# Four attention products in one place in the feed-forward, outputs behind them, and a new order of evictions and layer norm in attention

## What was changed

In `ffn`, the two pairs of attention products (ahead of group 0 and at group 11) become one set of four at group 14, means first and then values; the four output projections move from groups 2, 6, 14, 17 to 16, 19, 22, 25. Two of the four products are evicted by VectorE and two by ScalarE, ahead of its gelu of group 15. VectorE does the transposes and layer norm of that stage first. In attention, the projections of step pair 4 start ahead of the attention products; ScalarE evicts the third column of pairs 0 and 4 one block of exponentials sooner; small instructions ahead of and behind the gelus call the exponential's and the gelu's tables. The layer norm of the super-chunk after next is spread over all four pairs, with its loads moved to match, and the transposed exponentials of step 5 go to `q_fm` instead of `H_rot`.

```diff
--- before.py
+++ after.py
@@ -36,7 +36,7 @@
 RR = 3
 VR = 6
 P_AT = (0, 2)
-FFN_AT = {2: "out20", 6: "out21", 11: "av", 14: "out30", 17: "out31"}
+FFN_AT = {14: "av", 16: "out20", 19: "out21", 22: "out30", 25: "out31"}
 
 
 def bank_table(nsc):
@@ -52,9 +52,6 @@
 
     def ffn(i, first):
         banks[0] = RING
-        if not first:
-            fill(("av", 8 * i - 4), AVB)
-            fill(("av", 8 * i - 3), AVC)
         for g in range(32 + LAG):
             if g < 32:
                 fill(("h", i, g))
@@ -63,8 +60,10 @@
                     fill(("q2", i, rc), S_BANKS[0][rc])
             at = None if first else FFN_AT.get(g)
             if at == "av":
-                fill(("av", 8 * i - 2), AVB)
-                fill(("av", 8 * i - 1), AVC)
+                fill(("av", 8 * i - 4), AVB)
+                fill(("av", 8 * i - 3), AVC)
+                fill(("av", 8 * i - 2))
+                fill(("av", 8 * i - 1))
                 fill(("vm", i))
             elif at:
                 fill(("o", i - 1, int(at[3]), int(at[4])))
@@ -77,16 +76,18 @@
                 fill(("qk", i + 1, 0))
             if n == 0:
                 fill(("vm", 0), AVB)
+            if s == 4:
+                fill(("qk", i + 1, 2 * s))
             if s >= 4:
                 fill(("av", n - 4), AVB)
                 fill(("av", n - 3))
             scores_end(n)
             scores_end(n + 1)
-            if s:
+            if s in (2, 6):
                 fill(("qk", i + 1, 2 * s))
                 fill(("s2", n), AVB)
             fill(("qk", i + 1, 2 * s + 1))
-            if s == 0:
+            if s in (0, 4):
                 fill(("s2", n), AVB)
             fill(("qk", i + 1, 2 * s + 2))
             fill(("qk", i + 1, 2 * s + 3))
@@ -316,7 +317,7 @@
         i, k = n // 8, n % 8 // 2
         if i + 2 >= nsc:
             return 4 * i
-        return 4 * i + (1 + (k == 3) if i else max(0, k - 1))
+        return 4 * i + (1 + k // 2 if i else max(0, k - 1))
 
     def x_tile(t):
         if t < 8 and t % 4 >= 2:
@@ -369,6 +370,8 @@
             return wq[:, 1536 * j:1536 * j + 1536]
         if n % 8 >= 6 and n < last - 2:
             return k_fm[n // 8 % 2][:, 1536 * (n % 2):1536 * (n % 2) + 1536]
+        if n % 8 == 5 and n < last - 8:
+            return q_fm[n // 8 % 2][:, 0:1536]
         return H_rot[:, 0:1536] if n % 2 else AT[:]
 
     def blocks_of(n):
@@ -475,6 +478,8 @@
                     sp.wait_ge(*full_of(("av", n - 4)))
                 elif n % 8 == 0 and n:
                     sp.wait_ge(*full_of(("av", n - 4)))
+                elif n % 8 == 5 and n < last - 8:
+                    sp.wait_ge(*full_of(("s2", n + 2)))
                 elif 2 <= n % 8 < 6 or n >= last - 2:
                     sp.wait_ge(*full_of(("av", n - 2)))
                 sp.wait_ge(d_w, 16 * (turn_at(n) + 1))
@@ -508,11 +513,11 @@
                     store(4 * i - 3)
                     turn(8 * i - 1)
                     load_res(4 * i - 1)
-                    store(4 * i - 2)
-                    load_res(4 * i)
                     turn_xn(i + 1)
                     load_x(4 * i + 8)
                     load_x(4 * i + 9)
+                    store(4 * i - 2)
+                    load_res(4 * i)
                     load_res(4 * i + 1)
                     store(4 * i - 1)
                 else:
@@ -528,9 +533,9 @@
                         load_res(1)
                     elif s == 3:
                         load_res(4 * i + 2)
-                    elif s == (2 if i else 5):
+                    elif s == (1 if i else 5):
                         load_x(4 * i + 10)
-                    elif s == 6:
+                    elif s == (5 if i else 6):
                         load_x(4 * i + 11)
                     elif s == 7:
                         store(4 * i)
@@ -780,6 +785,13 @@
                 av_values(n)
                 av_values(n + 1)
 
+            def av_four(n):
+
+                for j in range(4):
+                    av_means(n + j)
+                for j in range(4):
+                    av_values(n + j)
+
             def project_out(i, cc, half):
                 key = ("o", i, cc, half)
                 out = free_for(pe, key)
@@ -907,8 +919,6 @@
             def ffn(i):
                 for rc in range(2):
                     pe.wait_ge(*read_of(("p", i, rc)))
-                if i:
-                    av_two(8 * i - 4)
                 for g in range(32 + LAG):
                     if g < 32:
                         hidden(i, g)
@@ -916,7 +926,7 @@
                         second_rank(i, g - LAG)
                     at = FFN_AT.get(g) if i else None
                     if at == "av":
-                        av_two(8 * i - 2)
+                        av_four(8 * i - 4)
                         value_means(i)
                     elif at:
                         project_out(i - 1, int(at[3]), int(at[4]))
@@ -994,15 +1004,17 @@
                         qk(i + 1, 0)
                     if n == 0:
                         value_means(0)
+                    if s == 4:
+                        qk(i + 1, 2 * s)
                     if s >= 4:
                         av_two(n - 4)
                     scores(n)
                     scores(n + 1)
-                    if s:
+                    if s in (2, 6):
                         qk(i + 1, 2 * s)
                         scores2(n)
                     qk(i + 1, 2 * s + 1)
-                    if s == 0:
+                    if s in (0, 4):
                         scores2(n)
                     qk(i + 1, 2 * s + 2)
                     qk(i + 1, 2 * s + 3)
@@ -1072,7 +1084,8 @@
                 st = t % 4
                 ve.wait_ge(s_rstd, rstd_count(t))
                 if t >= 8:
-                    ve.wait_ge(p_a2, 8 * (t // 4) - 16 + (0 if t > 8 else 4, 6, 8, 8)[t % 4])
+                    ve.wait_ge(p_a2, 8 * (t // 4) - 16 +
+                               ((0, 4, 8, 8) if t > 11 else (4, 6, 8, 8))[t % 4])
                 if t > 8:
                     ve.wait_ge(v_tx, t - 8)
                 elif t >= 2:
@@ -1295,18 +1308,16 @@
             for i in range(nsc - 1):
                 t, n = 4 * i + 8, 8 * i - 1
                 if i:
+                    blocks(n)
+                    ln_apply(t - 2)
+                    xn_blocks(t - 2)
+                    ln_apply(t - 1)
+                    xn_blocks(t - 1)
                     av_out(n - 3)
                     av_out(n - 2)
-                    blocks(n)
+                    vm_add(i)
                     o_out(i - 1, 2, 0)
-                    ln_apply(t - 2)
-                    xn_blocks(t - 2)
                     o_out(i - 1, 2, 1)
-                    ln_apply(t - 1)
-                    xn_blocks(t - 1)
-                    av_out(n - 1)
-                    av_out(n)
-                    vm_add(i)
                     o_out(i - 1, 3, 0)
                     o_out(i - 1, 3, 1)
                     k_means(i)
@@ -1327,11 +1338,17 @@
                     if i + 2 < nsc:
                         if i == 0 and s < 4:
                             ln_stats(t + s // 2)
-                        elif s == (0 if i else 4):
-                            ln_apply(t)
-                            xn_blocks(t)
-                        elif s == (4 if i else 6):
-                            ln_stats(t + 2)
+                        elif i == 0:
+                            if s == 4:
+                                ln_apply(t)
+                                xn_blocks(t)
+                            else:
+                                ln_stats(t + 2)
+                        elif s in (0, 4):
+                            ln_apply(t + s // 4)
+                            xn_blocks(t + s // 4)
+                        else:
+                            ln_stats(t + 2 + s // 4)
                     if s == 0:
                         inverse(n)
                     inverse2(n)
@@ -1350,12 +1367,12 @@
                         ve.memset(z2[:], 1.0).then_inc(v_bob, 1)
                     if s >= 4:
                         o_out(i, (s - 4) // 2, 0)
-                        if i + 2 < nsc and s == 4:
+                        if i == 0 and s == 4:
                             ln_apply(t + 1)
                             xn_blocks(t + 1)
-                        elif i + 2 < nsc:
+                        elif i == 0:
                             ln_stats(t + 3)
-                        else:
+                        elif i + 2 == nsc:
                             k_sums(nsc - 1, 2 * s - 8, s)
                     if n == last - 2:
                         for j in range(2, 6):
@@ -1440,6 +1457,9 @@
         def _(ac):
             def gelu(i):
                 for g in range(32):
+                    if i and g == 15:
+                        av_out(8 * i - 2)
+                        av_out(8 * i - 1)
                     b = bank[("h", i, g)][0]
                     ac.wait_ge(*full_of(("h", i, g)))
```

(15 more changed lines are left out.)

## The computation

```python
def _chunked_attention(x, wq, bq, wk, bk, wv, bv, wo, bo):    # 16 heads of D = 64, chunks of T = 128
    ...
    s_intra = jnp.einsum('bhctd,bhcsd->bhcts', q, k) * scale
    a_intra = jax.nn.softmax(s_intra, axis=-1)
    intra = jnp.einsum('bhcts,bhcsd->bhctd', a_intra, v)
    k_means = k.mean(axis=3)
    v_means = v.mean(axis=3)
    s_inter = jnp.einsum('bhctd,bhjd->bhctj', q, k_means) * scale
    causal = chunk_pos[:, None] >= chunk_pos[None, :]
    s_inter = jnp.where(causal[None, None, :, None, :], s_inter, -jnp.inf)
    a_inter = jax.nn.softmax(s_inter, axis=-1)
    inter = jnp.einsum('bhctj,bhjd->bhctd', a_inter, v_means)
    out = intra + inter
    out = out.transpose(0, 2, 3, 1, 4).reshape(B, S, E)
    return jnp.einsum('bse,fe->bsf', out, wo) + bo

def _L0_ffn_ref(x, U1, V1, b1, U2, V2, b2):                   # 1024 -> 256 -> 4096 -> 256 -> 1024
    P = jnp.einsum('bsd,dr->bsr', x, U1)
    H = jax.nn.gelu(jnp.einsum('bsr,rf->bsf', P, V1) + b1)
    Q = jnp.einsum('bsf,fr->bsr', H, U2)
    return jnp.einsum('bsr,rd->bsd', Q, V2) + b2

xn = _layernorm(x, axis=-1)
x = x + _chunked_attention(xn, ...) + _L0_ffn_ref(xn, ...)    # x: (8, 8192, 1024) f32
```

## Where the time went without the edit

| | before |
|---|---|
| median of 3 runs | 1667.25 us (1657.81, 1667.25, 1858.78) |
| the profiled execution | 1662.78 us, span of its slowest core 1661.2 us |
| spans of the 8 cores | 1652.1 to 1661.2 us |
| mean granted TensorE clock | 0.998 to 1.000 |
| TensorE (PE) busy | 1595.4 us, 96% |
| VectorE (DVE) busy | 1062.3 us, 64% |
| ScalarE (ACT) busy | 1078.0 us, 65% |
| GpSimd (POOL) busy | 484.0 us, 29% |
| chain that ended last | PE 82%, ACT 7%, DMA 4%, issue 3%, DVE 2% |

### One profiled run, no edit

How to read it: one execution, slowest core, us unless ns; L and a number is a source line. 1 busy time by engine, 2 the same in 40 slices (tenths; PEclk the granted TensorE clock), 3 DMA queues, 4 the chain that set the end, 5 groups by cost and what they waited for, 6 DMA issues and landing times.

```text
span 1661.2 us, 35300 instructions; the slowest of 8 cores (1652.1 to 1661.2 us)
## 1 busy us (share of the span) xinstructions
PE 1595.4 (96%) x10029; PEld 784.0 (47%) x10160; DVE 1062.3 (64%) x1829; ACT 1078.0 (65%) x3272; POOL 484.0 (29%) x346
## 2 busy tenths in 40 slices
PE   6999999999999999999999999999999999999978
PEld 3444444444444444444444444444444454444455
DVE  3367565565756656576675756758576675866883
ACT  5446665666757566575766757667575665767785
POOL 3023142221413224142231423224142241523470
PEclk9999999999999999999999999999999999999999
DMA  9985547354573645646455474545635455362432
GB/s 175 196 190 156 149 121 203 106 145 138 147 198 105 173 110 158 180 112 178 118 157 150 133 193 114 157 117 153 204 103 177 108 156 170 112 192 68 145 123 102
DMA packets 133337, 244.64 MB, mean 147 GB/s; under 512 B 17568, under 2 KB 81056, under 8 KB 130336
## 3 DMA queue, kind: packets, MB, share of 16 engines
q1 hardware_dynamic: 129984, 226.65, 48.0%
q0 software_dynamic: 3168, 15.73, 5.4%
HBM read 158.95 MB, written 96.99 MB: 154 GB/s over the span
## 4 chain that ended last, share of the span: by engine, by line
PE 82%; ACT 7%; DMA 4%; issue 3%; DVE 2%; SPq 1%; DVEq 0%; POOL 0%; ACTq 0%; POOLq 0%
PE B L676 20%; PE B L874 12%; PE B L861 12%; PE B L794 12%; PE B L688 10%; ACT Ex L1478 5%; PE B L801 3%; PE B L650 3%; PE B L766 2%; PE B L720 2%; PE B L753 2%; DMA scr<-TT 1%; ACT L1478 1%; DMA H_rot<-scr 1%; DVE negm L1178 1%
## 5 line engine op out<-in xcount | busy, mean ns | idle before, releaser
L1445 ACT ACTIVATE H_rot<-B,small 128x512 bf16<-128x512 f32 x480 | 326.4, 687 | 200.3 <-PE B L861 200.1
L592 POOL TENSOR_TENSOR Ex<-Ex,rz 128x1024 bf16<-128x1024 bf16 x124 | 235.1, 1896 | 680.4 <-DVE rz L1219 680.3
L1478 ACT ACTIVATE Ex<-B,negm 128x128 bf16<-128x128 f32 x992 | 358.7, 409 | 53.3 <-DVE negm L1178 53.1
L861 PE MATMUL B<-P_fm,V 128*128 128x512 bf16 x916 | 271.1, 379 | 5.2 <-issue 2.2
L874 PE MATMUL B<-H_rot,U 128*128 128x512 bf16 x945 | 274.9, 379 | 0.8
L609 POOL TENSOR_TENSOR out_st<-out_st,bob 128x1024 f32<-128x1024 f32 x63 | 147.9, 2348 | 339.2 <-DMA out_st<-L_attn_hidden_states 333.5
L1478 ACT ACTIVATION_READ_ACCUMULATOR Ex<-B,negm 128x1 f32 x992 | 246.4, 248 | 0.0
L794 PE MATMUL B<-wo,attn 128*128 128x512 bf16 x955 | 225.8, 379 | 2.0 <-ACT wq L1468 1.4
L688 PE MATMUL B<-wv,xn_fm 128*128 128x512 bf16 x901 | 206.9, 379 | 19.5 <-ACT q_fm L1452 15.7
L676 PE MATMUL B<-xn_fm,wq 128*128 128x512 bf16 x960 | 218.6, 379 | 0.0
L676 PE MATMUL B<-xn_fm,wk 128*128 128x512 bf16 x960 | 216.3, 379 | 0.1
(11 more groups left out here) (154 smaller groups left out, 1876.3 us busy)
## 6 DMA issues: line engine op xcount, KB each, us to landing
scr<-TT SPq DMA_DIRECT2D x120, 384.0 KB, 2.7
out_st<-L_attn_hidden_states SPq DMA_DIRECT2D x63, 512.0 KB, 5.8
out<-out_st SPq DMA_DIRECT2D x63, 512.0 KB, 3.9
x_ring<-L_attn_hidden_states SPq DMA_DIRECT2D x224, 128.0 KB, 5.1
AT<-scr SPq DMA_DIRECT2D x184, 96.0 KB, 2.5
H_rot<-scr SPq DMA_DIRECT2D x184, 96.0 KB, 2.8
scr_x<-xn_bl SPq DMA_DIRECT2D x14, 1024.0 KB, 7.5
xn_fm<-scr_x SPq DMA_DIRECT2D x56, 256.0 KB, 5.7
```

What stands on the lines that cost most here:

```text
L592: gp.tensor_tensor(e, e, rz1[:, small_of(n)].unsqueeze(2) .to_broadcast([128, 8, 128]), ALU.mult).then_inc(p_norm, 1)
L861: mm = pe.matmul(out[:], V1[:, (g * 2 + rc) * 128:(g * 2 + rc + 1) * 128], P_fm[:, rc * 512:(rc + 1) * 512], start=(rc == 0), stop=(rc == 1))
L1445: ac.activation(h_of(g), B[b][:], AF.Gelu_apprx_tanh, bias=b1_f[:, g:g + 1]).then_inc(read[b], 1)
L1478: ex = ac.activation(ex_of(n)[:, (4 * r + p) * 128:(4 * r + p + 1) * 128], B[b][:, p * 128:(p + 1) * 128], AF.Exp, bias=negm[:, o + p:o + ...
```

## Timing with the edit

New time over old: 1.0157, so slower.

| | before | after |
|---|---|---|
| times (5 and 2 runs) | 1657.81 to 1667.46 us | 1686.65 and 1691.54 us |
| ratio, 95% interval | | 1.0157 (1.0124 to 1.0190): slower, by less than 2% |
| core 3, span in the profiled execution | 1657.4 us | 1685.2 us |
| core 3, mean granted TensorE clock | 1.000 | 0.990 |

In some executions of every kernel here at least one die runs at a lower clock, in four of the six runs of the changed kernel, the profiled one among them (the median of all six is 1899.81 us); such runs are left out of all times and ratios here, and the trace is read on core 3, which lies on the other die.

A forecast was written before the change was run, and what follows sets the result against it. TensorE, busy for 96% of the span at a granted clock of 1.0, was taken to bound the kernel. Idle time of 17.9 us less 5 us returned gave 13 us: from 1662.8 to 1650 us, 8 in 10 between 1636 and 1667.

The forecast's parts named there:

- what the late VectorE would cost: Opening attention: key sum about 7 us later, maxima about 1 us late, eating most of the table's 1.28 us.
- the 5 us predicted: Low-rank product, meeting the fourth query column's eviction: about a third of the gain comes back as a wait, 17.9 - 5.
- the prediction's own mechanism: Opening attention: late VectorE delays the maxima about 1 us; the low-rank product waits for the fourth column's bank.
- A term that wasn't there: Feed-forward's first product, behind the first pair of attention products: starts 0.16 us late, 2.2 us in 14 times to win.
- The wait of the second value product: After the feed-forward, for the bank held by ScalarE's eviction of the third query column: 15.7 us in 15 times, should go.
- The transposes for the four products: In the feed-forward: should land about 2 us before TensorE asks for them, so no wait counted.
- The strongest way to the other side: VectorE ends the feed-forward 3 us late rather than 1: plus 2 us in 14 super-chunks, about 1690 us.
- net gain of 13 us: Whole kernel: 17.9 us of TensorE idle time won, less 5 us back at the low-rank product.
- The 1690 us given for the other side: Time if VectorE ends the feed-forward 3 us late, shifting scores, exponentials and banks; slower by over 2% got 0.04.

## Afterwards

### Why the prediction was wrong

**The main cause.** The change makes VectorE end each feed-forward too late. The last of its four output evictions stands eight groups later, and the key sum behind them (the sum of the keys over each chunk) starts 6.84 us later measured against TensorE: 14.26 us ahead of the first scores of the attention stage before (891.68 and 905.94, the starts of the sum and of the scores on core 2; the same 14.26 us on core 3), 7.42 us ahead of the time TensorE was ready for them after (807.85 and 815.27 on core 3). The kernel before had 4.65 us of slack there: a second key sum of that length on VectorE cost nothing, and the evictions behind it then ended at the last moment. What is over is the wait of 2.19 us at the first scores in 13 super-chunks, 28.8 us in all on core 3; the lower clock behind it added 15.1 us on this core and 10.0 to 11.6 us on the three others of its die. The gain, 18.1 us at the second value product after the feed-forward, is smaller than that. That this is the cause was shown from both sides: with the key sum alone moved ahead of the attention evictions, where VectorE idles, the ratio was 0.990 and core 4 took 1640.2 us instead of 1654.8; and in the kernel before, with 7 us more work for VectorE at this place and no other change, it was 1.022, with a wait at the same scores of 32.6 us in 13 times. With the outputs two groups sooner in the changed kernel, the wait was 6.4 us in 13 times and the ratio 0.995.

**The step that failed: what the late VectorE would cost.** The prediction saw the key sum start about 7 us later and said that the maxima of the first scores, which VectorE takes behind it, would come about 1 us late. That would eat most of the 1.28 us won by loading the exponential's table early, with 5 us in all handed back by the low-rank product, the last of the stage's first group of projections. Two things in that step were wrong.

- The size. With the two evictions of the feed-forward's second product put ahead of the layer norm statistics on VectorE, the maxima were measured 2.1 us late, and not 1 us. In that run the low-rank product, which the prediction had named as the place, gave back 23.1 us in 14 times, 1.65 us each, where the 5 us predicted are about a third of a microsecond each, and the kernel was slower than before (ratio 1.0077). The price of the prediction's own mechanism was over four times its estimate.
- The place. The prediction counted the two evictions of the second product among what stands behind the key sum, and didn't ask what they release. `bank_table` gives that product the banks `S_BANKS[0]`, the same two in which the first scores of the attention stage are written. In the trace the scores wait for just these evictions. So TensorE meets VectorE's lateness one query column into the stage, before any maximum, and not at the low-rank product, which stands several products later. The eviction could not go ahead of the statistics by itself: in the trace it starts at 815.84, right behind them, with its input complete some 2.3 us sooner. The Trainium skill says the same of the engine ("TensorE: Matmul & The Clock Gate", section "Architectural detail: the array is 16× 32×32, not 1× 128×128": ScalarE and VectorE work strictly in the order of their queues); this trace agrees, with that 815.84.

**What the prediction left out: the clock.** It reckoned with a granted clock of 1.0 throughout. On core 3 the clock fell to its lower level behind 10 of the 13 waits, and the query products took 233.7 instead of 218.6 us. That is a third of the 43.9 us lost at this place on this core.

**A term that wasn't there.** The prediction counted 2.2 us as to be won because the feed-forward's first product started 0.16 us late in 14 times. No run shows it as a wait: on core 2, where it was read, 44 of the 960 matmul records of this line are missing, one of them at each of the 14 places, and on core 3, where none is missing, there is no gap. That leaves the 15.7 us at the value product.

**What was right.** The wait of the second value product, 15.7 us in 15 times, did go, by the earlier table load and the earlier eviction together; the two were not tried apart. The transposes for the four products came in time but for 1.5 us in two waits on core 3 (0.4 to 3.6 us on the three others of its die). The strongest way to the other side was the right one, VectorE late at the end of the feed-forward. It was put at 3 us of lateness, where 2.2 us of wait and the clock were enough, and it should have been the likeliest case: most of the slack could be had from the trace of before, where VectorE idles for 4.4 us between the key sum and the scores, against 7 us of delay.

```profile
897.78 0.69 DVE L1067 BATCH_NORM_STATS2 bns<-x_ring 128x6 f32<-128x512 f32 x1 [1.22 <-DMA x_ring<-L_attn_hidden_states]
...
899.86 0.69 DVE L1067 BATCH_NORM_STATS2 bns<-x_ring 128x6 f32<-128x512 f32 x1 [0.49 <-DMA x_ring<-L_attn_hidden_states]
...
904.17 1.29 DVE L1130 CAST Q_fm<-B 128x512 bf16<-128x512 f32 x2 [2.71 <-PE B L874]
```

**What was luck.** Two numbers of the prediction came near a measured one for other reasons. Its net gain of 13 us is near what the change brings once VectorE is in time (with the key sum moved, 9.9 to 14.6 us on cores 4 to 7, and 16 us by the ratio of 0.990), but it was reached by counting 2.2 us that weren't there and taking off 5 us for a lateness that this run doesn't have. The 1690 us given for the other side, beside 1686.65 and 1691.54 measured, left out both the clock and the gain at the value product, 15.1 and 18.1 us on core 3, which nearly cancel.

### What to carry to other kernels

When a change moves work of an engine that has idle time, add up all that this engine still has to do before its next deadline, in its own order, and set the sum against the moment when the busiest engine needs the result; a share of 64% busy says nothing of that. The deadline is found in the table of banks: ask of every eviction which later product writes the same bank. If the order is late, look for a wait of the same engine earlier in the stage that a piece of independent work can fill: here one line moved turned a loss of 1.6% into a gain of 1.0%.

### What the runs showed of the hardware

Waits of some 2 us were enough here to lower the clock of an engine that is busy for the rest of the time. With waits of up to 0.8 us at the first scores (the change with its outputs two groups sooner), and with waits of up to 1.8 us at the low-rank product (the change with the evictions ahead of the statistics), every core of the profiled execution stayed at 0.999 to 1.000. With waits of 2.2 to 2.5 us (the change) the cores had 0.988 to 0.993 in the two runs of the table, and with 2.5 to 2.8 us (the kernel before with two and a half key sums) 0.988 to 0.997. It isn't certain for a single wait, and a longer one isn't surer: after the change 10 of the 13 on core 3 had a fall behind them and 7 or 8 on cores 0 to 2, and with two and a half key sums 3 of the 13 on core 3 and 8 on core 4. What decides it was not tried.
